# A 460-column pattern instead of 200 behind each indirect transfer, from the first turn of attention on

### Which function is being tuned?

```python
x = x + 0.5 * _L0_ffn_ref(_layernorm(x), ...)    # router, top 2 of 8 experts, shared expert
x = x + _L0_attn_ref(_layernorm(x), ...)         # windows of 128, top 32 scores, softmax, norm
x = x + 0.5 * _L0_ffn_ref(_layernorm(x), ...)
...
    logits = normed.astype(jnp.float32) @ router_w.T
    probs = jax.nn.softmax(logits, axis=-1)
    top_v, top_i = jax.lax.top_k(probs, top_k)
    gates = jax.nn.softmax(top_v, axis=-1)
...
    for e in range(E):
        y = _swiglu(normed, gate_up_w[e], down_w[e])
        out = out + comb[:, e, None] * y
    out = out + _swiglu(normed, shared_gate_up_w, shared_down_w)
```

### Which lines change?

The tile `still` grows to 460 columns. The pattern's length becomes a variable that is 200 while the first layer's eight steps of routing are issued (their scatters, and the scatters of results woven between them) and 460 from there on: for the rest of the first layer's results, the second layer's scatters of rows and all of its results.

```diff
+PAUSE = 460
+SHORT_PAUSE = 200
...
-        still = sb("still", [P, 2, 200], I32)
+        still = sb("still", [P, 2, PAUSE], I32)
...
+            columns = SHORT_PAUSE
+
             def apart_in_time():
 
                 n = next(rests)
                 if n >= 2:
                     pool.wait_ge(rested, n - 1)
-                pool.iota(still[:, n % 2, :], pattern=[[1, 200]], base=0, channel_multiplier=0).then_inc(rested, 1)
+                pool.iota(still[:, n % 2, 0:columns], pattern=[[1, columns]], base=0, channel_multiplier=0).then_inc(rested, 1)
...
                 scatter(R % RING, turn)
+            columns = PAUSE
             pool.wait_ge(ld_c, 16 * 5)
             for a, A, J, *_ in TURNS:
```

### What does the profiler show before the change?

The page is one execution under the profiler, slowest core; times in us unless marked ns, Lnnn a source line. Parts: engine busy times, 40 slices in busy tenths (PEclk is TensorE's granted clock), DMA queues, the critical chain, the costliest instruction groups (busy, mean ns, idle before and its releaser), DMA issues.

```text
span 646.3 us, 15747 instructions
## 1 busy us (share of the span) xinstructions
PE 518.6 (80%) x3928; PEld 468.1 (72%) x3928; DVE 390.6 (60%) x1785; ACT 338.9 (52%) x816; POOL 438.7 (68%) x806
## 2 busy tenths in 40 slices
PE   3777798878889998988896179877589987999882
PEld 2646687768789898877794068665588787899872
DVE  5586754632246886995897759797557361222464
ACT  3444445364345877745865067674555463544430
POOL 1566787887778447578388706867678787766553
PEclk9786989999889999999999579997799899999997
DMA  6925746465676544664220453421455665676894
GB/s 179 311 57 177 224 160 201 166 208 191 223 254 242 183 173 164 230 231 159 95 97 33 130 181 129 156 103 37 140 197 176 218 216 189 210 254 232 296 325 149
DMA packets 88021, 117.89 MB, mean 182 GB/s; under 512 B 11848, under 2 KB 60880, under 8 KB 87936
## 3 DMA queue, kind: packets, MB, share of 16 engines
q1 hardware_dynamic: 76208, 96.75, 44.7%
q0 software_dynamic: 9312, 19.16, 8.6%
q10 hardware_dynamic: 2416, 0.99, 0.8%
HBM read 26.57 MB, written 26.19 MB: 82 GB/s over the span
## 4 chain that ended last, share of the span: by engine, by line
PE 45%; issue 13%; DVE 11%; DMA 10%; POOL 8%; ACT 7%; SPq 4%; another core or an unknown queue 2%; DVEq 1%; ACTq 0%; POOLq 0%
PE ps_y L732 11%; PE ps_g L718 10%; PE ps_h L723 5%; PE ps_u L723 4%; DMA xin<-rows 4%; POOL results L1578 3%; POOL rows L1549 3%; DMA raw_dn<-in_dnw 3%; DVE xres L1308 2%; PE ps_x L712 2%; POOL still L1535 2%; PE w L676 2%; ACT zz L845 2%; PE w L630 1%
## 5 line engine op out<-in xcount | busy, mean ns | idle before, releaser
L1578 POOL DMA_INDIRECT results<-raw_gu,idx x163 | 162.2, 995 | 99.6 <-ACT raw_gu L941 54.7
L732 PE MATMUL ps_y<-dn_t,raw_gu 128*128 x978 | 142.9, 283 | 27.7 <-issue 14.6
L732 PEld LDWEIGHTS ps_y<-dn_t,raw_gu 128*128 128x128 f32 x978 | 124.0, 194 | 38.4 <-issue 37.9
L1549 POOL DMA_INDIRECT rows<-zz,s_idx x128 | 127.7, 997 | 33.1 <-issue 18.5
L718 PE MATMUL ps_g<-x_t,raw_dn 128*128 128x128 f32 x978 | 141.9, 283 | 0.0
L718 PEld LDWEIGHTS ps_g<-x_t,raw_dn 128*128 128x128 f32 x978 | 127.5, 199 | 2.6 <-issue 2.5
L941 ACT COPY raw_gu<-ps_y 128x128 f32<-128x128 f32 x163 | 43.0, 264 | 131.8 <-PE ps_y L732 80.6
L935 ACT ACTIVATE sil<-ps_g 128x384 f32<-128x384 f32 x163 | 79.9, 490 | 41.6 <-PE ps_g L718 26.5
L931 ACT ACTIVATE x_t<-ps_x,bf_c,gf_c 128x128 f32<-128x128 f32 x163 | 75.3, 462 | 47.3 <-PE ps_x L712 35.4
L1535 POOL IOTA still<- 128x200 int32 x291 | 90.3, 310 | 5.7
L1381 DVE TENSOR_TENSOR raw_gu<-sil,ps_h 128x384 f32<-128x384 f32 x81 | 44.6, 551 | 81.5 <-PE ps_h L723 34.9
(11 more groups left out here) (167 smaller groups left out, 754.7 us busy)
## 6 DMA issues: line engine op xcount, KB each, us to landing
raw_dn<-gu_t SPq DMA_DIRECT2D x163, 384.0 KB
xin<-rows SPq DMA_DIRECT2D x163, 64.5 KB
yg<-results SPq DMA_DIRECT2D x15, 512.0 KB
results<-raw_gu,idx POOLq DMA_INDIRECT x163
rows<-pads SPq DMA_DIRECT2D x40, 64.5 KB
rows<-pads SPq DMA_DIRECT2D x5, 451.5 KB
rows<-zz,s_idx POOLq DMA_INDIRECT x128
out<-xres SPq DMA_DIRECT2D x7, 256.0 KB
```

The costliest lines, as they stand in the source:

```text
L732: t = pe.matmul(ps_y[:, 0, :], h_t[:, k4, c * P:(c + 1) * P], dn[:, bass.ds(off + c * D, D)], start=(c == 0), stop=(c == FC - 1))
L1549: pool.indirect_dma_start(xs, bass.IndirectOffsetOnAxis(s_idx[n][:, c, k:k + 1], 0), zz[n][:, k, c, :], None).then_inc(scat[n], 16)
L1578: pool.indirect_dma_start(yt, bass.IndirectOffsetOnAxis(idx[:, ky:ky + 1], 0), yb[:, ky, :], None).then_inc(yst[ky], 16)
```

### How long did it take before?

| | before |
|---|---|
| median of 3 runs | 651.6 us (650.38 to 652.39) |
| profiled execution, its own time | 648.16 us |
| its span | 646.3 us |
| mean granted TensorE clock | 0.935 |
| PE busy | 518.6 us (80%) |
| GpSimd (POOL) busy | 438.7 us (68%) |
| VectorE (DVE) busy | 390.6 us (60%) |
| ScalarE (ACT) busy | 338.9 us (52%) |
| chain that ended last | PE 45%, issue 13%, DVE 11%, DMA 10%, POOL 8%, ACT 7%, SPq 4% |

### Did it help?

Run time went up by 1.2%.

| | before | after |
|---|---|---|
| median of 10 runs each | 650.5 us (644.7 to 656.1) | 657.2 us (654.7 to 661.8) |
| ratio, 95% interval | | 1.0125 (1.0083 to 1.0166) |
| profiled execution, its own time | 648.2 us | 660.1 us |
| its span | 646.3 us | 658.2 us |
| POOL busy | 438.7 us | 476.3 us |

The change made the kernel 1.25% slower, about 8 us. The two profiled executions lie 12 us apart, more than the medians (6.7 us), so lengths read from one pair of traces carry some us of chance. From the last scatter of step 7 to the first of step 9 the executions on this page took between 127.6 and 136.4 us, and the longest had the patterns of before there. (Steps are numbered through: 0 to 7 are the first layer's routing, 8 to 15 the second's.)

What follows compares the result with a forecast made beforehand. GpSimd was taken to set the pace in two second-layer routing stretches: 25 steps x 0.23 us is 5.7 us, with backlog perhaps adding 1 or 2 and weave slack offsetting it. Expected 656.5 us, between 649.5 and 661.5.

Steps and rivals of the forecast that it cites:

- four statements about places: Cost falls in two second-layer routing stretches, about 17 and 8 steps of 0.23 us; none elsewhere, including results near 577 us.
- its own sum of 5.7 us: Second layer's routing: about 17 plus 8 GpSimd steps, each 0.23 us longer, 25 x 0.23.
- The pattern's cost: GpSimd's pattern behind each indirect transfer: about 0.88 ns a column, so 460 columns about 540 ns, 0.23 us more.
- The second layer's steps 9 and 10: First stretch where GpSimd sets the pace, 339.07 to 367.86 us: about 17 steps, each 0.23 us longer.
- the backlog ahead of the stretch: GpSimd's backlog ahead of 339 us may add 1 or 2 us.
- Steps 11 and 12: Second stretch where GpSimd sets the pace, 441.66 to 453.10 us: about 8 steps, each 0.23 us longer.
- Steps 13 to 15: Second layer's last routing steps: no cost, as the chain of waits does not run on GpSimd there.
- two stretches only: GpSimd sets the pace only at 339.07 to 367.86 and 441.66 to 453.10 us, where loads wait for the last scatter.
- The long run of results behind the last scatter: Near 577 us: costs nothing, since each transfer waits 0.67 us after pattern and copy, more than the pattern grows.
- The way to the other side: Wider spacing cuts DMA collisions, so waits for loaded rows shrink more than patterns cost; then about 647 us; faster 0.24.

### Why was the prediction right in its time and partly wrong in its place?

The main cause of the 1.25% is time on GpSimd's in-order line. 173 patterns became 0.217 us longer, 37.5 us in all. Between the two profiled executions, which lie 11.9 us apart, about 10 us of that show, in two stretches where the line had too few waits to give up; between the medians it is 6.7 us. The largest part, 5.8 us, lies in steps 13 to 15 (the second layer's routing is steps 8 to 15), a stretch of 103.0 us before and 108.8 us after, in which TensorE's waits for loaded rows rose from 6.0 to 16.9 us and its wait for VectorE from 0.9 to 4.7 us. The granted clock was lower too, 0.913 instead of 0.935, but TensorE's busy time rose by only 3.1 us over the whole span and by 1.1 us in that stretch.

The forecast was 656.5 us and the measured median 657.2 us, but of the four statements about places two held. Some of the closeness is luck. The forecast lies 4.9 us above the 651.6 us it started from, less than its own sum of 5.7 us, while the kernel before came out at 650.5 us in the ten runs and the loss at 6.7 us.

- The pattern's cost. Forecast 0.23 us for each of about 200 patterns, 46 us; measured 0.217 us for 173, 37.5 us. The slope taken from patterns of 31 and 200 columns held.
- The second layer's steps 9 and 10. Forecast 3.9 us (17 x 0.23), perhaps 1 or 2 more for the backlog ahead of the stretch. Measured from the first scatter of step 9 to the last of step 10: 36.6 us before, 41.2 after, 41.3 with the patterns long only up to step 10, 37.9 with them long only from step 11 on, so with 200 columns in this stretch. 21 patterns stand in it, 21 x 0.217 is 4.6 us. GpSimd waited 1.0 us for another engine before, 0.8 of it right ahead of the first scatter, so nearly nothing was hidden. Right for the stretch.
- Steps 11 and 12. Forecast 1.8 us, because the chain of waits of before ends on GpSimd there. Measured: 51.5 us before, 51.1 after, 51.7 with the patterns long only from step 11 on, so nothing. Up to the start of the part that the chain shows, GpSimd had waited 6.7 us for ScalarE (3.4 + 1.8 + 1.5 us, 1.4 of it right ahead of the first scatter); the 26 patterns of the stretch grew by 26 x 0.217, or 5.6 us, and those waits went instead. GpSimd's waits in the stretch, before:

```profile
POOL rn L1557 <- ACT rn L898: 3.4, 1, 3.4
...
POOL rows L1549 <- ACT raw_gu L941: 1.8, 3, 1.4
...
POOL results L1578 <- ACT raw_gu L941: 1.5, 1, 1.5
```

- Steps 13 to 15. This is the step that failed: the prediction let GpSimd set the pace in two stretches only, those where the chain of waits ran on it, and put no cost here. The chain of before runs through TensorE there, and I took that for room on GpSimd. But 53 patterns grow by 53 x 0.217, or 11.5 us, and GpSimd's waits for other engines in these 103 us were 9.7 us, so the waits of before alone would have let 1.8 us through. Measured were 5.8, because not all of those waits could be given up: 4.5 us remained after. At one place the path is plain: GpSimd came later to the attention's three vector operations, VectorE's routing in step 14 ran beside them and took 9.05 us instead of 5.33, and TensorE waited for what came behind it. With the patterns long only from step 11 on the kernel was 1.11% slower (0.62 to 1.60) and this stretch took 108.8 us; with them long only up to step 10 it took 103.8 us.
- The long run of results behind the last scatter. Forecast: nothing. Measured 90.2 us before and 90.8 after; a transfer still starts every 2.12 us, and the wait ahead of it fell from 0.67 to about 0.47 us, by what the pattern had grown. Right.
- The way to the other side, that wider spacing would shorten TensorE's waits for loaded rows, did not come: they were 30.5 us before and 44.8 after.

So the sum of 5.7 us was near the measured loss (6.7 us by the medians, 8.1 by the ratio) for reasons that were half wrong: 1.8 us of it were placed where there was room, the 5.8 us of steps 13 to 15 had no term, and in the traces the stretches together grew by 10.6 us, nearly twice the sum. How much of the early 4.6 us reaches the end is not settled: with the patterns long only up to step 10 the kernel was 0.39% slower, interval -0.04 to 0.83%.

That lost time on the line costs even with less written is borne out by a kernel that wrote only 8 columns but waited for their completion: it was 2.87% slower than before (2.26 to 3.48), with VectorE busy 381.7 us instead of 390.6 and TensorE waiting 62.9 us for loaded rows instead of 30.5. It is no clean proof. A wait of exactly 0.217 us was not measured, and with 8 columns and no wait the kernel was 2.0% slower than with 200 as well (1.40 to 2.59%), in a profile where TensorE waited only 25.3 us for loaded rows. So the slope doesn't go on downward, and the cause of that is open. Nor is it shown how much of the change's loss came through VectorE being slowed beside GpSimd's vector operations; at one place it was 3.7 us (9.05 - 5.33).

### What carries over to other kernels?

To price extra time on an engine that runs in order, cut the span at its milestones and set, in each stretch, what is added against the time that this engine waits there for others, whichever engine the chain of waits names: the chain tells which engine won, not by how little. The excess alone can be too low. Here 11.5 us against 9.7 us of waits let 5.8 us through, because some waits stayed and the late engine held up another, while 5.6 us against 6.7 let through none. Before trusting a stretch of one trace, look how far it moves between executions of code that is the same there.

### What did the runs show of the hardware that was not expected?

Small VectorE instructions stood still beside GpSimd's tensor operations and ended with them. After the change, in VectorE's timeline (start us, us, instruction):

```profile
353.50 2.43 DVE L1271 TENSOR_SCALAR upto<-bend 128x8 f32<-128x8 f32 x1
355.97 1.27 DVE L1273 TENSOR_TENSOR listed<-upto 128x8 f32<-128x8 f32 x1
```

and in GpSimd's:

```profile
354.61 1.27 POOL L1561 TENSOR_TENSOR rn<-rn,ga_b 128x512 f32<-128x512 f32 x1
355.96 1.26 POOL L1563 TENSOR_TENSOR rn<-rn,ba_b 128x512 f32<-128x512 f32 x1
```

Instructions on 8 columns took 2.43 and 1.27 us, where the same two took 0.16 to 0.24 us in the kernel before, and ended within 0.05 us of GpSimd's (355.93 beside 355.88, 357.24 beside 357.22). The Trainium skill says in "SBUF — State Buffer", in its summary of rules for kernel authors, that of a VectorE instruction in a two-port mode or with two SBUF inputs and a GpSimd one that reads SBUF the second to issue blocks until the first is done. The trace agrees for the second of the two, a TENSOR_TENSOR that started 0.01 us behind GpSimd's and ended 0.02 us after it. The first had started 1.11 us ahead of GpSimd's tensor operation, while a transfer was running on GpSimd, so the order of these two alone does not account for it. How much of VectorE's extra 10.6 us of busy time is of this kind was not added up.

A wait of GpSimd for its own pattern's completion did not cost the same everywhere: the next transfer then started 0.28 us behind an 8-column pattern when it scattered rows, and 0.83 us behind it when it scattered results, against 0.17 us for either without the wait.
